# Gate statistics rows summed once and masked by head, first chunk loads issued by three queues

### What is the reference?

```python
def stats(p):
    m = p.mean(-1, keepdims=True)
    r = jnp.sqrt(jnp.clip((p * p).mean(-1, keepdims=True), 1e-08))
    mx = p.max(-1, keepdims=True)
    return jnp.concatenate([broadcast(m), broadcast(r), broadcast(mx)], -1)
head_in = jnp.concatenate([hb] + [stats(p) for p in branches] + list(branches), -1)
hmid = jax.nn.gelu(head_in @ W1 + b1, approximate=False)
```

### What was edited?

The first sum is made once: `pick` now has ones in the columns of all four heads, so that one group of eight matmuls puts the same sum into the rows of every head, and VectorE multiplies it by a mask per head (`of_head`, ones in the rows of that head) into `wst`. The masks are made by two reductions of the identity matrix. The 16 loads of gate weights go from SP to GpSimd's queue, with a semaphore of their own (`s_w1`), for which VectorE and TensorE wait in their constants. The ten loads of batches 0 and 1 of group 0 go from SP to ScalarE's queue, ahead of `side_by_side(0)`; those of batches 2 and 3, and all later groups, stay on SP.

```diff
+        half_head, of_head = K.sb(st, "half_head", [P, P // 2]), K.sb(st, "of_head", [P, H])
...
-        s_w, s_c, s_half = p.dma(1, 10 + 4 * NBR), p.sig(1, 2), p.sig(1, 2 + 4)
-        s_m, s_ma, s_tw0 = p.sig(1, 1 + H), p.sig(1, 1 + H), p.sig(1, 9 + B)
+        s_w, s_w1, s_c, s_half = p.dma(1, 10), p.pool_dma(1, 4 * NBR), p.sig(1, 2), p.sig(1, 3)
+        s_head, s_m, s_ma, s_tw0 = p.sig(1, 2), p.sig(1, 2), p.sig(1, 1 + H), p.sig(1, 9 + B)
...
+        def load_chunks(engine, g, b):
+
+            s = g % NS
+            units = K.tinv_d[b * T + g * GC:b * T + (g + 1) * GC].rearrange("c j h i -> j c (h i)")
+            engine.dma_start(mp[block(b), s, :, :, :].rearrange("p c h i -> p c (h i)"), units).then_inc(s_in[s].sem, 16)
+            for n, x in enumerate((qT, kT)):
+                src = K.qk_d[n].rearrange("k (x d) t -> d (k x) t", d=D)[:, :, b * L + g * GC * CH:b * L + (g + 1) * GC * CH]
+                engine.dma_start(x[half_of(b // 2), s, b % 2, :, :], src).then_inc(s_in[s].sem, 16)
+            for n in range(2):
+                tok = K.qkv_d[1 + n, b * L + g * GC * CH:b * L + (g + 1) * GC * CH, :]
+                engine.dma_start(kv[block(b), s, n, :, :], tok.rearrange("(c i) f -> i c f", i=CH)).then_inc(s_in[s].sem, 16)
+
         def on_sp():
...
-                for b in range(B):
-                    units = ...
-                    sp.dma_start(mp[block(b), s, :, :, :].rearrange("p c h i -> p c (h i)"), units).then_inc(s_in[s].sem, 16)
...
+                for b in range(0 if g else B // 2, B):
+                    load_chunks(sp, g, b)
...
-            sp.dma_start(w1m[0:D, 0, :], a["gW1"][C + 3 * D * PLACED[0]:C + 3 * D * PLACED[0] + D, :]).then_inc(s_w.sem, 16)
-            for n in range(NBR):
...
-                sp.dma_start(w1b[(n % 2) * D:(n % 2 + 1) * D, n // 2, :], a["gW1"][r:r + D, :]).then_inc(s_w.sem, 16)
...
         def on_pool():
+            pool.dma_start(w1m[0:D, 0, :], a["gW1"][C + 3 * D * PLACED[0]:C + 3 * D * PLACED[0] + D, :]).then_inc(s_w1.sem, 16)
+            for n in range(NBR):
...
+                pool.dma_start(w1b[(n % 2) * D:(n % 2 + 1) * D, n // 2, :], a["gW1"][r:r + D, :]).then_inc(s_w1.sem, 16)
             for s in range(STEPS):
...
+            for b in range(B // 2):
+                load_chunks(act, 0, b)
             side_by_side(0)
...
-                for n in range(4):
-                    c = (n + 1) * 2 * NG - 1
-                    dve.memset(pick[:, c:c + 1], 1.0).then_inc(s_half.sem, 1)
+                every = pick[:, 2 * NG - 1:].rearrange("p (x r) -> p x r", r=2 * NG)
+                dve.memset(every[:, :, 0:2 * H:2], 1.0).then_inc(s_half.sem, 1)
+                dve.tensor_reduce(half_head[:, :], K.ident[:, :].rearrange("p (x n) -> p x n", n=2), AX, ALU.add).then_inc(s_head.sem, 1)
+                dve.wait_ge(s_head.sem, s_head.at(0, 1))
+                dve.tensor_reduce(of_head[:, :], half_head[:, :].rearrange("p (x h) -> p h x", h=H), AX, ALU.add).then_inc(s_head.sem, 1)
                 dve.wait_ge(s_w.sem, s_w.at(0))
...
                 dve.wait_ge(s_m.sem, s_m.at(0, 1))
+                dve.wait_ge(s_w1.sem, s_w1.at(0))
                 dve.tensor_tensor(w1b[:, :, :], w1b[:, :, :], pX[:, 0:2, :], ALU.add).then_inc(s_ma.sem, 1)
+                dve.wait_ge(s_m.sem, s_m.at(0, 2))
+                dve.wait_ge(s_head.sem, s_head.at(0))
                 for h in range(H):
-                    dve.wait_ge(s_m.sem, s_m.at(0, h + 2))
-                    dve.tensor_copy(wst[:, h, :], pS).then_inc(s_ma.sem, 1)
+                    dve.tensor_scalar(wst[:, h, :], pS, of_head[:, h:h + 1], None, ALU.mult).then_inc(s_ma.sem, 1)
...
                 pe.wait_ge(s_w.sem, s_w.at(0))
+                pe.wait_ge(s_w1.sem, s_w1.at(0))
...
-                for h in range(H):
-                    if h:
-                        pe.wait_ge(s_ma.sem, s_ma.at(0, h + 1))
-                    for n in range(NBR):
-                        for s in range(2):
-                            c = 2 * NG - 1 - (s * NG + (n // 2) * 2 * H + h * 2 + n % 2)
...
+                for n in range(NBR):
+                    for s in range(2):
+                        c = 2 * NG - 1 - (s * NG + (n // 2) * 2 * H + n % 2)
+                        i = pe.matmul(pS, pick[:, c:c + P], w1s[:, n, s, :], start=(n + s == 0), stop=(n == NBR - 1 and s == 1))
+                i.then_inc(s_m.sem, 1)
```

More of the change, by code:

```diff
@@ L1000, in scores_of @@
             return pU[:, 0, 6 * D:6 * D + H * CH].rearrange("p (h i) -> p h i", h=H)
+        def load_chunks(engine, g, b):
[8 more added lines that the diff above has]
+                engine.dma_start(kv[block(b), s, n, :, :], tok.rearrange("(c i) f -> i c f", i=CH)).then_inc(s_in[s].sem, 16)
         def on_sp():
             def chunks_in(g):
-                s = g % NS
                 if g >= NS:
@@ L1011, in chunks_in @@
                         after(sp, s_ku[n], free)
-                for b in range(B):
-                    units = K.tinv_d[b * T + g * GC:b * T + (g + 1) * GC].rearrange("c j h i -> j c (h i)")
-                    sp.dma_start(mp[block(b), s, :, :, :].rearrange("p c h i -> p c (h i)"), units).then_inc(s_in[s].sem, 16)
[L1015 to L1020, removed]
+                for b in range(0 if g else B // 2, B):
+                    load_chunks(sp, g, b)
             def chunks_out(g):
@@ L1030, in on_sp @@
                 chunks_in(g)
-            sp.dma_start(w1m[0:D, 0, :], a["gW1"][C + 3 * D * PLACED[0]:C + 3 * D * PLACED[0] + D, :]).then_inc(s_w.sem, 16)
-            for n in range(NBR):
-                r = C + 3 * D * PLACED[n]
-                if n:
-                    sp.dma_start(w1m[(n % 2) * D:(n % 2 + 1) * D, n // 2, :], a["gW1"][r:r + D, :]).then_inc(s_w.sem, 16)
-                for s in range(2):
-                    sp.dma_start(w1s[:, n, s, :], a["gW1"][r + (s + 1) * D:r + (s + 2) * D, :]).then_inc(s_w.sem, 16)
-            for n in range(NBR):
-                r = C + 3 * NBR * D + D * PLACED[n]
-                sp.dma_start(w1b[(n % 2) * D:(n % 2 + 1) * D, n // 2, :], a["gW1"][r:r + D, :]).then_inc(s_w.sem, 16)
             sp.dma_start(w1h[:, :, :], a["gW1"][0:C, :].rearrange("(k p) n -> p k n", p=P)).then_inc(s_w.sem, 16)
@@ L1086, in on_pool @@
         def on_pool():
+            pool.dma_start(w1m[0:D, 0, :], a["gW1"][C + 3 * D * PLACED[0]:C + 3 * D * PLACED[0] + D, :]).then_inc(s_w1.sem, 16)
+            for n in range(NBR):
+                r = C + 3 * D * PLACED[n]
+                if n:
+                    pool.dma_start(w1m[(n % 2) * D:(n % 2 + 1) * D, n // 2, :], a["gW1"][r:r + D, :]).then_inc(s_w1.sem, 16)
+                for s in range(2):
+                    pool.dma_start(w1s[:, n, s, :], a["gW1"][r + (s + 1) * D:r + (s + 2) * D, :]).then_inc(s_w1.sem, 16)
+            for n in range(NBR):
+                r = C + 3 * NBR * D + D * PLACED[n]
+                pool.dma_start(w1b[(n % 2) * D:(n % 2 + 1) * D, n // 2, :], a["gW1"][r:r + D, :]).then_inc(s_w1.sem, 16)
             for s in range(STEPS):
@@ L1445, in constants @@
                 i.then_inc(s_m.sem, 1)
-                for h in range(H):
-                    if h:
-                        pe.wait_ge(s_ma.sem, s_ma.at(0, h + 1))
-                    for n in range(NBR):
-                        for s in range(2):
-                            c = 2 * NG - 1 - (s * NG + (n // 2) * 2 * H + h * 2 + n % 2)
-                            i = pe.matmul(pS, pick[:, c:c + P], w1s[:, n, s, :], start=(n + s == 0), stop=(n == NBR - 1 and s == 1))
-                    i.then_inc(s_m.sem, 1)
+                for n in range(NBR):
+                    for s in range(2):
+                        c = 2 * NG - 1 - (s * NG + (n // 2) * 2 * H + n % 2)
+                        i = pe.matmul(pS, pick[:, c:c + P], w1s[:, n, s, :], start=(n + s == 0), stop=(n == NBR - 1 and s == 1))
+                i.then_inc(s_m.sem, 1)
                 pe.wait_ge(s_ma.sem, s_ma.at(0))
```

### What does the profiler show before the change?

How to read it: one execution, slowest core, us unless ns; L and a number is a source line. 1 busy time by engine, 2 the same in 40 slices (tenths; PEclk the granted TensorE clock), 3 DMA queues, 4 the chain that set the end, 5 groups by cost and what they waited for, 6 DMA issues and landing times. The chain is left out here.

```text
span 1909.9 us, 45702 instructions
## 1 busy us (share of the span) xinstructions
PE 1350.4 (71%) x17342; PEld 967.4 (51%) x17342; DVE 1410.5 (74%) x3160; ACT 984.1 (52%) x1882; POOL 478.1 (25%) x373
## 2 busy tenths in 40 slices
PE   3688888888225725899999999999998971005950
PEld 2354555455225724766676766677775651004830
DVE  3699999999259972367888888888887647995146
ACT  0476766676112201155778777877778740003740
POOL 0144544454310000001111111211112210005776
PEclk9798888888667866599999999999999755556995
DMA  8366776676988657577666666666755110603776
GB/s 110 95 201 175 205 197 202 171 203 195 136 136 194 166 185 129 134 187 186 167 180 179 183 173 167 179 173 178 179 136 150 46 61 26 194 0 90 192 220 205
DMA packets 502775, 300.09 MB, mean 157 GB/s; under 512 B 240544, under 2 KB 477216, under 8 KB 502048
## 3 DMA queue, kind: packets, MB, share of 16 engines
q1 hardware_dynamic: 468864, 264.38, 53.4%
q0 software_dynamic: 6288, 20.98, 4.1%
q10 hardware_dynamic: 27408, 11.80, 3.3%
HBM read 167.85 MB, written 129.20 MB: 156 GB/s over the span
## 5 line engine op out<-in xcount | busy, mean ns | idle before, releaser
L1091 POOL TENSOR_TENSOR pr<-br,wk 128x1024 f32<-128x1024 f32 x64 | 135.7, 2120 | 703.7 <-DVE two L1344 556.4
L470 DVE SCALAR_TENSOR_TENSOR acc<-proj,cw,acc 128x512 f32<-128x512 f32 x288 | 258.1, 897 | 39.6 <-ACT acc L434 32.8
L537 PE MATMUL pP<-hT,wqkv 128*128 128x512 f32 x384 | 226.0, 720 | 26.1 <-ACT acc L434 18.8
L1889 ACT ACTIVATE hgT<-pT,scT 128x128 f32<-128x128 f32 x128 | 51.3, 453 | 185.9 <-PE pT L1869 185.9
L824 PE MATMUL pf<-vwin,band 128*96 128x88 f32 x512 | 79.1, 332 | 95.2 <-DMA band<-taps_d 95.2
L1189 DVE SCALAR_TENSOR_TENSOR xx<-pU,nrk,kv 128x128 f32<-128x128 f32 x256 | 77.5, 344 | 67.0 <-PE pU L1401 63.4
L824 PEld LDWEIGHTS pf<-vwin,band 128*96 128x96 f32 x512 | 78.2, 193 | 95.9 <-issue 52.2
L537 PEld LDWEIGHTS pP<-hT,wqkv 128*128 128x128 f32 x384 | 74.9, 215 | 94.5 <-issue 59.2
L629 POOL TENSOR_TENSOR short<-vs,fs 128x512 f32<-128x512 f32 x32 | 38.7, 1208 | 287.8 <-ACT sil L400 287.4
L1401 PEld LDWEIGHTS pU<-state,kq 64*64 64x64 f32 x2048 | 82.0, 143 | 53.2 <-issue 49.2
L1720 POOL DMA_INDIRECT hg<-h_d,toku x64 | 70.0, 1094 | 133.8 <-DVE hot L1799 114.1
(11 more groups left out here) (256 smaller groups left out, 3687.3 us busy)
## 6 DMA issues: line engine op xcount, KB each, us to landing
qkv_d<-tm SPq DMA_DIRECT2D x48, 512.0 KB, 3.4
qk_d<-sil SPq DMA_DIRECT2D x32, 512.0 KB
kv<-qkv_d SPq DMA_DIRECT2D x128, 128.0 KB
br<-qkv_d SPq DMA_DIRECT2D x128, 128.0 KB, 2.9
chT<-vT_d SPq DMA_DIRECT2D x128, 128.0 KB, 3.0
xw<-in_x SPq DMA_DIRECT2D x16, 512.0 KB
hT_d<-hT SPq DMA_DIRECT2D x16, 512.0 KB, 5.2
vT_d<-vs SPq DMA_DIRECT2D x16, 512.0 KB, 3.4
```

The costliest lines, as they stand in the source:

```text
L470: dve.scalar_tensor_tensor(acc[:, m % 3, :], proj[:, m, at:at + WIN], cw[:, m, tap:tap + 1], acc[:, m % 3, :], ALU.mult, ALU.add).then_inc ...
L537: i = pe.matmul(pP[:, m % 2, :], wqkv[:, k, m // 2, (m % 2) * P:(m % 2 + 1) * P], hT[:, t % 2, k, :], start=(k == 0), stop=(k == KT - 1))
L1091: pool.tensor_tensor(pr[:, :, :, :, :].rearrange("p k h n d -> p (k h n) d"), groups(t), wk[:, t // GT % 2, t % GT, :, :, :].rearrange("p ...
```

### What were the times without the change?

| | us |
|---|---|
| median of three runs (lowest, highest) | 1916.36 (1914.58, 1922.02) |
| profiled execution | 1911.64 |
| its span, first to last instruction | 1909.9 |
| TensorE busy (matmuls) | 1350.4 (71%) |
| VectorE busy | 1410.5 (74%) |
| ScalarE busy | 984.1 (52%) |
| GpSimd busy | 478.1 (25%) |
| mean granted clock of TensorE | 0.819 of full speed |

### Did it help?

Faster: a run takes 0.76% less time than it did.

The changed kernel takes 1899.03 us in the median of 12 runs (1894.71 to 1908.05), the kernel before, run beside it on the same chip, 1913.49 us (12 runs, 1908.8 to 1922.02). The ratio is 0.9924, with a 95% interval of 0.9908 to 0.994: 14.5 us less, between 11.5 and 17.6. The profiled execution took 1896.47 us for a span of 1894.2.

A forecast was written before the change was run, and what follows sets the result against it. TensorE bounds the stage's long middle, but two early stretches, first loads and constants block, were taken to move the end directly. -11.4 (statistics) - 4.9 (loads) = -16.3 us, from the median 1916.36 to 1900.1 us; range 1892 to 1909.

The forecast's parts named there:

- Statistics rows: Constants block: three of four groups of statistics matmuls go, three products and two reductions are added; -11.4 us.
- First loads: Start of the stage: group 0's 20 loads issued half by SP, half by ScalarE, so the first step starts 4.9 us earlier.
- next to the issue bound: Choice of -4.9 us for the first loads: -5.7 if issue sets the pace, plus 0.9 for gate loads sharing DMA engines.
- The gate loads on GpSimd: Moving the gate loads off SP gains nothing by itself; they land by 737 us, with 27 us of cover.
- What is late next: First tile's loads: cover shrinks from 34 to 22 us, SP's pause from 16.1 to 4.7; nothing there becomes the bound.
- The clock: TensorE's granted clock around the first steps keeps the pattern of before: 0 us, bounds -11 to +6.5.
- the rival in which the first six steps stay low: TensorE's clock stays low through the first six steps: +6.5 us on the forecast, 1906.6 us; chance 0.12.
- The DMA engines set the pace: Rival on the start: first loads land when they did, only the statistics' -11.4 us stay, 1905.0 us; chance 0.18.

The follow-up runs named there:

- the repeats: Second timings beside each other: the change with group 1 and gate loads waiting for group 0, 1898.62 us (0.9922); the change itself, 1899.75 us (0.9932).

### Why was the prediction right or wrong?

The time was forecast at 1900.1 us and is 1899.03; the sum of -16.3 us stands against -14.5 (-17.6 to -11.5). The two largest terms fared differently.

*Statistics rows, -11.4 us (-11.6 to -10.6): right.* 4.99 us where there were 16.41 in the first profile: -11.4. At the low clock throughout it is 16.64 or 16.66 against 5.00, -11.7, a tenth beyond the bound, since the first of the four groups had run in 3.54 us at a partly higher clock. Products cost 0.28 us instead of 0.34, the reductions 0.27 each, 0.54 together instead of 0.4, and they are covered in full.

*First loads, -4.9 us: wrong.* It measured between +0.2 and +0.7 us in two profiles, well inside the bounds of -5.7 and +1.8 but not near the value taken. The step that failed is "next to the issue bound". Issue did end 5.3 us sooner. The rate that the text asked for, some 230 GB/s, was nearly reached too, with 222. But 1.06 of the 3.42 MB that moved were other loads: the gate weights, for which 0.33 MB and 0.9 us had been counted, and 0.53 MB of group 1, which SP begins as soon as its shortened list ends and which the sum left out (0.30 MB before). Even with nothing else in flight group 0 needs 11.7 us, a gain of 3.5 and not of 5.7: at the 259 to 282 GB/s of the windows above 2.36 MB take 8.4 to 9.1 us.

That the loads ended 3.74 us behind the last issue had been read as the issue setting the old pace. The run with both queues in one half speaks against it: its issue took 6.0 us, and its start was still 14.67. So the old start went, as far as this run tells, by how fast loads into one half landed, and the gain that the split can bring comes from filling both halves at once.

That a microsecond gained at the start also moves the end by as much was taken for granted too; with 3.7 to 4.0 us gained at the first scores by letting the other loads wait, the repeats show no difference that can be told from none.

*The gate loads on GpSimd, 0 us: right as to the wait, wrong as to the price.* An issue took about 0.52 us ((724.32 - 716.03) / 16), all were issued by 724.32 us, 51 us ahead of the first statistics matmul, and nothing waited. But group 0 came later for them: 1.8 us by themselves, 2.9 us within the change.

*What is late next: right in its conclusion.* SP in the changed kernel:

```profile
763.52 1.79 SPq L1032 DMA_DIRECT2D delta_d<-do  x4
...
777.99 0.56 SPq L1057 DMA_DIRECT2D br<-fir_d  x1
...
790.45 1.30 SPq L1063 DMA_DIRECT2D chT<-vT_d  x2
798.09 3.17 SPq L1032 DMA_DIRECT2D delta_d<-do  x4
...
803.17 1.12 PE L1477 MATMUL pX<-ident,br 128*128 128x128 f32 x4
```

The cover of the first tile's loads is 25.2 us (22 forecast, 34 before), SP's pause 6.3 (4.7 forecast). The first transposes come at 803.17 us, not at 793. Of these 10 us, 5.1 are the start that did not get shorter, and 7.2 the longer way from the first scores to the statistics (6.0 of them the clock, 1.2 the idle time ahead of 742.58 us); the stage began 2.4 us sooner than in the profile before.

*The clock, 0 us: as to the change right, as a reading of one profile not.* The rows looked like the rival in which the first six steps stay low, +6.5 us. The second profile of before is low there as well, so the rise at 750.6 us was no property of the kernel.

*The rivals.* "The DMA engines set the pace" has the start's outcome: a gain of nothing. It does not have its reason, as the engines moved 222 GB/s in the changed start and up to 282 with the other loads out of the way, against 175 before. On the base of 1913.49 us it would give 1902.1 us and the forecast 1897.2, and 1899.03 lies between, so the time alone does not decide; the traces do. The mechanism is not the one that the Trainium skill (DMA: Bandwidth & Descriptors, Rules for kernel authors) was named for there, as loads to the two halves overlapped well.

That the forecast lay so near is luck, in two parts. The 1900.1 us start from 1916.36, the median of three runs, and with twelve the kernel before has 1913.49. And a remainder stands in for the loads' 4.9 us: taking the second profile of before, the rows give -11.6 for the statistics, +0.5 for the start and +1.1 for the first steps, about -10 us; the timing gives -14.5 (11.5 to 17.6 less), and 0.68% or -13.0 (8.6 to 17.4 less) in the repeat. So -10 lies outside the first interval and inside the second. The 3 to 4 us between may lie behind step 6. Over the thirteen profiles that have the constants in one block, the stretch from step 6's scores to the end takes 1119.8 to 1123.7 us with four sums (five profiles, 1122.7 in the middle); with one sum it takes 1113.5 to 1119.4 in seven profiles and 1127.8 in the eighth (1118.0 in the middle). But two profiles of one kernel, 1116.2 and 1127.8, are 11.6 us apart there, and no row says what would make these steps shorter, so it is not shown.

### What carries over to other kernels?

Splitting an issue over queues moves the end only as far as the bytes that are then released early are the urgent ones: count every load that the freed queues will start next, and let the others wait for the first group. Set the forecast for such a split by the bytes in the stretch over a rate read where loads go to the same partitions, and by the issue only where that is longer. A difference of a few us between two single profiles is to be held against a second profile of the same kernel before it is put down to the change.

### What did the runs show of the hardware?

- Two queues whose loads went to different halves of the partitions moved 259 to 282 GB/s; the same loads with both queues in one half 181 to 208, at a DMA share as high or higher (1.13 to 1.26 against 0.95 to 1.21). A DMA share near 1 was no sign that the engines could give no more.
- One and the same kernel, run again, had its first six steps at 1.2 GHz throughout in one profile and some three of them at 2.4 GHz in the other, 6.0 us apart up to the first statistics matmul (43.61 and 37.61 us), though the two had stood idle alike (54.68 and 54.59 us) ahead of the first scores.
